# Rebuilding the first stage of a graph-network kernel: 11-column count one-hots from the targets alone, sources turned after them, one long gather per list, the inverse root in a later block

## The edit

- Each one-hot of the high digit of a slot has 11 columns (`HI`) in a field of 32, where it had 32 columns counted from the window's first digit. The buffer is zeroed once, early. Each of a tile's three windows has a row group of its own in PSUM, 32 rows each, and the three are no longer accumulated in one; the copy of the counts and the spreading matrix have 96 rows.
- The count one-hots wait for the targets' gathers alone. The cast of the sources and the copies to `idx` stand behind the one-hots in VectorE's order, the sources' transposes behind the spreading products in TensorE's.
- The nine gathers of 128 elements per list for `run_c` become one of 1152.
- The inverse root (`inverse_root`, four operations on 128x784) moves from the end of `prepare` (and of `count_pass`) to the end of VectorE's program in `gin_first`; `deg` and `sqdeg` live on until there.

```diff
+    HI = WP[0] * T // 16
...
-        iota_hi = sb("iota_hi", [P, W, 32], BF16)
+        iota_hi = sb("iota_hi", [P, W, HI], BF16)
...
                     for g in range(G):
                         pool.indirect_dma_start(run[:, kind, g, :], None, lists[kind],
                                                 bass.IndirectOffsetOnAxis(ap=start_i[:, g:g + 1], axis=0)
-                                                ).then_inc(run_in, 16)
+                                                ).then_inc(targets_in if kind else sources_in, 16)
                 pool.wait_ge(start_ready, 2)
                 for kind in (1, 0):
-                    for k in range(9):
-                        pool.indirect_dma_start(run_c[:, kind, k, :], None, lists[kind],
-                                                bass.IndirectOffsetOnAxis(ap=start_c[0:GB, k:k + 1], axis=0)
-                                                ).then_inc(run_c_in, 16)
+                    pool.indirect_dma_start(run_c[:, kind, :], None, lists[kind],
+                                            bass.IndirectOffsetOnAxis(ap=start_c[0:GB, 0:1], axis=0)
+                                            ).then_inc(run_c_in, 16)
...
                     for w in range(W):
                         j = (s % CT) * W + w
-                        ins = nc.tensor.matmul(bank[k][0:32, at:at + 16], hot_hi[:, u, j, :], hot_lo[:, u, j, :],
-                                               start=w == 0, stop=w == W - 1)
+                        ins = nc.tensor.matmul(bank[k][32 * w:32 * w + 32, at:at + 16], hot_hi[:, u, j, :],
+                                               hot_lo[:, u, j, :], start=True, stop=True)
...
+                for w in range(W):
+                    rows = slice(32 * w, 32 * w + 32)
+                    ins = nc.vector.tensor_scalar(spread[rows, :, :], spread_at[rows, :, :], float(W0[w] - 4 * 32 * w), None,
+                                                  ALU.is_equal)
+                ins.then_inc(d, 1)
+
+                nc.vector.memset(hot_hi[:, :, :, :], 0.0).then_inc(bias_split, 1)
                 dve.wait_ge(near_in, 16 * (G + 1))
...
-                dve.wait_ge(run_in, 16 * 2 * G)
+                dve.wait_ge(targets_in, 16 * G)
                 nc.vector.tensor_tensor(keys[:, :, :], run[:, 1, :, :], wide(base[:, 0:G], P), ALU.subtract).then_inc(d, 1)
-                nc.vector.tensor_copy(srcs[:, :, :], run[:, 0, :, :]).then_inc(srcs_ready, 1)
...
                     nc.vector.tensor_tensor(
-                        hot_hi[:, u, :, :].rearrange("p (s w) a -> p s w a", w=W),
-                        hi_i[:, at].rearrange("p (s w) -> p s w", w=W).unsqueeze(3).to_broadcast([P, CT, W, 32]),
-                        iota_hi[:, :, :].unsqueeze(1).to_broadcast([P, CT, W, 32]), ALU.is_equal).then_inc(hot_ready, 1)
+                        hot_hi[:, u, :, 0:HI], wide(hi_i[:, at], HI),
+                        iota_hi[:, 0, :].unsqueeze(1).to_broadcast([P, CT * W, HI]), ALU.is_equal).then_inc(hot_ready, 1)
...
+                dve.wait_ge(sources_in, 16 * G)
+                nc.vector.tensor_copy(srcs[:, :, :], run[:, 0, :, :]).then_inc(srcs_ready, 1)
+                dve.wait_ge(run_c_in, 16 * 2)
...
-                dve.wait_ge(root_ready, 1)
-                inverse_root(nc, dve, c, deg, sqdeg, rs0, d, 9 + NB + 9)
...
                 run_pipeline(dve, sh, step, -4, S, K)
+                inverse_root(nc, dve, c, c["deg"], c["sqdeg"], rs0, root_step, 0)
```

More of the change, by code:

```diff
@@ L179, in graph_kernel @@
             "rsdeg": sb("rsdeg", [P, sh.S * T]),
+            "deg": sb("deg", [P, sh.S * T]),
+            "sqdeg": sb("sqdeg", [P, sh.S * T]),
             "sp_passed": ctx.enter_context(nc.semaphore("sp_passed")),
@@ L231, in prepare @@
         base_c = sb("base_c", [GB, 9])
-        later = sb("later", [SB, 9])
         row = sb("row", [SB, G + 1])
@@ L238, in prepare @@
         start_i = sb("start_i", [SB, G], I32)
-        starts = sb("starts", [SB, 1])
-        start_c = sb("start_c", [SB, 9], I32)
-        run_c = sb("run_c", [GB, 2, 9, P], I32)
+        start_c = sb("start_c", [SB, 1], I32)
+        run_c = sb("run_c", [GB, 2, 9 * P], I32)
         srcs_c = sb("srcs_c", [GB, 9, P])
@@ L261, in prepare @@
         hot_lo = sb("hot_lo", [P, 2, CT * W, 16], BF16)
[L262 to L267, removed]
+        spread_at = sb("spread_at", [32 * W, 4, P])
+        spread = sb("spread", [32 * W, 4, P], BF16)
+        counts = sb("counts", [32 * W, S, 16], BF16)
         pad_src = sb("pad_src", [1, sh.PAD], I32)
@@ L276, in prepare @@
         first_in, lists_in, weights_in = sem("p_first_in"), sem("p_lists_in"), sem("p_weights_in")
-        near_in, run_in = sem("p_near_in"), sem("p_run_in")
+        near_in, targets_in, sources_in = sem("p_near_in"), sem("p_targets_in"), sem("p_sources_in")
         above_ready, row_ready, start_ready = sem("p_above"), sem("p_row"), sem("p_start")
@@ L313, in _ @@
                                allow_small_or_imprecise_dtypes=True))
-                made(pool.iota(iota_hi[:, :, :], pattern=[[-WP[0] * T // 16, W], [1, 32]], base=0, channel_multiplier=0,
+                made(pool.iota(iota_hi[:, :, :], pattern=[[0, W], [1, HI]], base=0, channel_multiplier=0,
                                allow_small_or_imprecise_dtypes=True))
@@ L323, in _ @@
                                    allow_small_or_imprecise_dtypes=True))
-                made(pool.iota(later[:, :], pattern=[[P, 9]], base=0, channel_multiplier=0,
-                               allow_small_or_imprecise_dtypes=True))
                 pool.wait_ge(consts, n_consts[0])
@@ L398, in _ @@
                     nc.scalar.activation(counts[:, lo:hi, :].rearrange("p s b -> p (s b)"),
-                                         bank[k][0:32, 0:(hi - lo) * 16], ACT.Copy).then_inc(bank_read, 1)
+                                         bank[k][0:32 * W, 0:(hi - lo) * 16], ACT.Copy).then_inc(bank_read, 1)
                 act.wait_ge(deg_ready, NB)
-                nc.scalar.activation(sqdeg[:, :], deg[:, :], ACT.Sqrt).then_inc(root_ready, 1)
+                nc.scalar.activation(c["sqdeg"][:, :], c["deg"][:, :], ACT.Sqrt).then_inc(root_ready, 1)
                 act.wait_ge(bias_in, 16)
@@ L418, in _ @@
                 pe.wait_ge(selected, 1)
[L419 to L424, removed]
                 pe.wait_ge(held_ready, 1)
@@ L448, in _ @@
                     ins.then_inc(spread_done, 1)
+                pe.wait_ge(srcs_ready, 1)
+                for b in range(NB):
+                    for w in range(W):
+                        ins = nc.tensor.matmul(bank[2 + 2 * b][:, w * P:w * P + SB], srcs[:, b * W + w, :],
+                                               c["ident"][0:SB, 0:SB], is_transpose=True, start=True, stop=True)
+                    ins.then_inc(turned, 1)
                 pe.wait_ge(held_c_ready, 1)
@@ L485, in _ @@
                 dve.wait_ge(consts, n_consts[0])
-                nc.vector.tensor_scalar(spread[:, :, :], spread_at[:, :, :], 0.0, None, ALU.is_equal).then_inc(d, 1)
+                for w in range(W):
+                    rows = slice(32 * w, 32 * w + 32)
[3 more added lines that the diff above has]
+                nc.vector.memset(hot_hi[:, :, :, :], 0.0).then_inc(bias_split, 1)
                 dve.wait_ge(near_in, 16 * (G + 1))
@@ L494, in _ @@
                                                op0=ALU.mult, op1=ALU.add).then_inc(start_ready, 1)
[L495 to L498, removed]
+                nc.vector.scalar_tensor_tensor(out=start_c[:, :], in0=row[:, G:G + 1], scalar=float(P),
+                                               in1=within[:, G:G + 1], op0=ALU.mult, op1=ALU.add).then_inc(start_ready, 1)
                 dve.wait_ge(w_split, 1)
                 nc.vector.tensor_tensor(c["w_lo"][:, :], w_all[:, :], f32(c["w_hi"][:, :]), ALU.subtract).then_inc(w_split, 1)
-                dve.wait_ge(run_in, 16 * 2 * G)
+                dve.wait_ge(targets_in, 16 * G)
                 nc.vector.tensor_tensor(keys[:, :, :], run[:, 1, :, :], wide(base[:, 0:G], P), ALU.subtract).then_inc(d, 1)
-                nc.vector.tensor_copy(srcs[:, :, :], run[:, 0, :, :]).then_inc(srcs_ready, 1)
                 dve.wait_ge(d, 5)
@@ L525, in _ @@
                     dve.wait_ge(turned, b + 1)
-                    nc.vector.tensor_copy(from_banks(c["idx"], b), banked(1 + b)).then_inc(d, 1)
-                for b in range(NB):
-                    dve.wait_ge(turned, NB + b + 1)
                     nc.vector.tensor_scalar(from_banks(slot_i, b), banked(4 + b), 1.0, None,
@@ L534, in _ @@
                 dve.wait_ge(slots_ready, NB + 2)
+                dve.wait_ge(bias_split, 6)
                 for k in range(NCH):
@@ L546, in _ @@
                         iota_lo[:, :].unsqueeze(1).to_broadcast([P, CT * W, 16]), ALU.is_equal).then_inc(hot_ready, 1)
[L547 to L550, removed]
+                dve.wait_ge(sources_in, 16 * G)
```

(25 more changed lines are left out.)

## What the kernel has to compute

```python
def _gin_conv(x, edge_index, Wa, ba, Wb, bb):
    src, dst = (edge_index[0], edge_index[1])
    agg = jax.ops.segment_sum(x[src], dst, num_segments=x.shape[0])
    h = x + agg
    h = jnp.maximum(h @ Wa + ba, 0.0)
    return h @ Wb + bb

def _gcn_layer(x, W, b, src, dst, deg_inv_sqrt, n_nodes):
    xw = x @ W
    norm = deg_inv_sqrt[src] * deg_inv_sqrt[dst]
    msg = xw[src] * norm[:, None]
    agg = jax.ops.segment_sum(msg, dst, num_segments=n_nodes)
    return agg + b

# second block: self loops are added, then
deg = jax.ops.segment_sum(jnp.ones_like(src, dtype=x.dtype), dst, num_segments=n_nodes)
deg_inv_sqrt = jnp.where(deg > 0, jax.lax.rsqrt(jnp.maximum(deg, 1.0)), 0.0)

h = jnp.maximum(_layernorm(x, axis=-1), 0.0)
x = x + gin(h)      # _gin_conv, relu, _gin_conv
h = jnp.maximum(_layernorm(x, axis=-1), 0.0)
x = x + gcn(h)      # _gcn_layer, relu, _gcn_layer, relu
```

## Where the time went without the edit

| | before |
|---|---|
| median of three runs | 3880.09 us (3874.7 to 3882.7) |
| the profiled execution, its own time | 3865.48 us |
| span of the profile | 3863.3 us |
| busy: PE / DVE / ACT / POOL | 3603.0 / 3364.9 / 3080.2 / 2213.7 us |
| mean DMA rate | 219 GB/s |

### One profiled run, no edit

One profiled execution on the slowest core, in us unless ns is written; L12 is line 12 of the kernel. 1 busy time (PEld: TensorE's weight loads), 2 busy tenths in 40 slices (PEclk: granted clock), 3 DMA queues, 4 the chain that ended last, 5 costly groups with the idle time before them and its releaser, 6 DMA issues. The chain is left out here.

```text
span 3863.3 us, 101869 instructions
## 1 busy us (share of the span) xinstructions
PE 3603.0 (93%) x24664; PEld 3236.3 (84%) x24764; DVE 3364.9 (87%) x9995; ACT 3080.2 (80%) x7263; POOL 2213.7 (57%) x2520
## 2 busy tenths in 40 slices
PE   2699999999999899999999999997999997999998
PEld 2699999999999788888888888886888886888887
DVE  6899999999999588888888888886888887899998
ACT  0588888888888699999999999997777776677776
POOL 6555555555555344444444444442777776777776
PEclk9999999999999899999999999998999999999999
DMA  1454555555545477878877788785777776899999
GB/s 31 126 163 164 163 164 166 165 165 164 163 163 164 152 244 249 249 251 250 249 248 250 247 250 250 251 248 176 225 228 230 227 228 207 294 318 321 322 320 299
DMA packets 389431, 844.55 MB, mean 219 GB/s; under 512 B 69500, under 2 KB 70913, under 8 KB 389347
## 3 DMA queue, kind: packets, MB, share of 16 engines
q1 hardware_dynamic: 310664, 667.95, 49.9%
q0 software_dynamic: 76448, 174.95, 18.9%
q10 hardware_dynamic: 2266, 1.06, 0.1%
HBM read 535.57 MB, written 308.51 MB: 218 GB/s over the span
## 5 line engine op out<-in xcount | busy, mean ns | idle before, releaser
L1498 POOL DMA_INDIRECT c_gat<-g_rows,c_ix x882 | 881.4, 999 | 339.4 <-issue 218.9
L1253 POOL DMA_INDIRECT b_gat<-h,b_ix x588 | 608.7, 1035 | 273.6 <-POOL b_ix L1250 150.6
L1019 POOL DMA_INDIRECT a_xg<-in_x_dram,a_ix x588 | 591.4, 1006 | 274.5 <-POOL a_ix L1016 150.7
L48 PE MATMUL a_psB<-w_hi,a_at_lo 128*128 128x256 f32 x1568 | 514.1, 328 | 0.7 <-DVE a_at_lo L1080 0.7
L1598 PE MATMUL c_psT<-c_hot,c_gat_lo 128*128 128x480 f32 (+13 forms) x1470 | 485.8, 341 | 0.0
L1598 PE MATMUL c_psT<-c_hot,c_gat_hi 128*128 128x480 f32 (+13 forms) x1470 | 448.9, 325 | 0.0
L49 PE MATMUL a_psB<-w_lo,a_at_hi 128*128 128x256 f32 x1568 | 441.2, 281 | 0.0
L50 PE MATMUL a_psB<-w_hi,a_at_hi 128*128 128x256 f32 x1568 | 440.9, 281 | 0.0
L1607 PE MATMUL c_psZ<-wg,c_sums 128*128 128x128 f32 x3136 | 423.6, 278 | 0.0
L1512 DVE TENSOR_SCALAR c_hot<-iota,key_c 128x480 fp32r<-128x480 f16 (+7 forms) x882 | 403.1, 503 | 12.5 <-PEq L757 12.5
L1607 PEld LDWEIGHTS c_psZ<-wg,c_sums 128*128 128x128 f32 x3136 | 383.2, 192 | 0.0
(11 more groups left out here) (183 smaller groups left out, 10839.1 us busy)
## 6 DMA issues: line engine op xcount, KB each, us to landing
h<-a_hout SPq DMA_DIRECT2D x196, 512.0 KB, 3.1
b_own<-h SPq DMA_DIRECT2D x196, 512.0 KB
c_own<-g_rows SPq DMA_DIRECT2D x392, 256.0 KB
x<-b_xs SPq DMA_DIRECT2D x196, 256.0 KB, 2.0
g_rows<-b_hn SPq DMA_DIRECT2D x196, 256.0 KB, 3.7
g_rows<-c_res SPq DMA_DIRECT2D x196, 256.0 KB
c_xs<-x SPq DMA_DIRECT2D x196, 256.0 KB
a_xg<-in_x_dram SPq DMA_DIRECT2D x195, 256.0 KB, 3.4
```

The source lines that it names most:

```text
L48: nc.tensor.matmul(acc, lo, moving_hi, start=start, stop=False)
L1019: pool.indirect_dma_start(xg[:, r, T + w, :], None, x, bass.IndirectOffsetOnAxis(ap=ix[:, r, w:w + 1], axis=0)).then_inc(gath_loaded[r], 16)
L1253: pool.indirect_dma_start(gat[:, r, w, :], None, h1, bass.IndirectOffsetOnAxis(ap=ix[:, r, w:w + 1], axis=0)).then_inc(gath_loaded[r], 16)
L1498: pool.indirect_dma_start(gat[:, r, w, :], None, g, bass.IndirectOffsetOnAxis(ap=ix[:, r, w:w + 1], axis=0)).then_inc(gath_loaded[r], 16)
```

## On the chip

Change in run time: -0.73%.

| | before | after |
|---|---|---|
| median of four runs | 3881.39 us (3874.7 to 3885.57) | 3851.13 us (3850.25 to 3854.38) |
| ratio, after to before | | 0.9927 (95%: 0.9915 to 0.9938) |
| second comparison | 3875.30 us | 3843.97 us; ratio 0.9918 (0.9897 to 0.9939) |
| span of the profiled execution | 3863.3 us | 3848.6 us |

The account below looks back on a forecast made before the run. VectorE's order in the first stage was taken to bound the kernel where the change acts; 7.6 + 11.8 + 8.0 - 1.9 = 25.5 us saved gave 3854 us, between 3844 and 3865.

Parts of the forecast that it names:

- Keys from the targets alone: First stage, VectorE's wait before the keys: without six source gathers the keys start 7.6 us sooner.
- The sources' cast and the copies moved behind the one-hots: First stage: an estimated 1.3 us leaves the way to the one-hots and comes back behind them; counted as nothing.
- The narrower one-hots: First stage, 14 one-hot pairs: each falls from 2.24 to 1.4 us, TensorE needing 1.29 us; 11.8 us saved.
- The inverse root: Leaves the first stage, saving 8.0 us; fills VectorE's idle time at the end of `gin_first`, charged 1.2 us.
- The zeroing and the two more spreading operations: First stage: they fall into a wait but may slow the gathers there; charged 0.7 us.
- The long gathers: First stage, GpSimd: they take work away that VectorE would now wait for; they save nothing more.
- The way to the other side: Tile passes: 784 steps each lose 0.06 us, 47 us against 25.5, giving 3902 us; slower 0.02.

Follow-up runs that it names:

- second comparison: The changed kernel once more, beside the one with the inverse root put back, on one chip, five rounds: 3843.97 us, ratio to before 0.9918.

## Afterwards

### Why the prediction was right, and the two terms that were mis-sized

**The main cause.** The kernel became 30.3 us faster at the median (3881.39 to 3851.13 us, ratio 0.9927, 0.9915 to 0.9938) because no pass over the tiles starts before the first stage ends, and that stage got 28.75 us shorter: the first pass over the tiles began at 80.70 us and not at 109.45 us. Undoing the parts one at a time showed where this comes from. With all 32 columns of the one-hots written again the first pass began 13.04 us later, with the inverse root put back 8.13 us later, with keys that wait for the sources' gathers too 7.60 us later. The three add up to 28.77 us. The whole kernel's ratio to before shows the first and the third of them (0.9968 and 0.9949, against 0.9927); the inverse root's share is read from the traces alone.

**Keys from the targets alone.** The forecast took 7.6 us, the time of the six sources' gathers, for which the keys would no longer wait. The keys started 7.68 us sooner. Right.

**The sources' cast and the copies moved behind the one-hots.** The forecast counted nothing, as what leaves the way to the one-hots comes back behind them. That way got 0.84 us shorter and the way behind them 0.65 us longer. Right, to 0.2 us.

**The narrower one-hots.** This is the larger of the two terms that were mis-sized, by 1.0 us. The 0.63 us for a high digit's 462 elements held to the hundredth. But the forecast let TensorE's 42 products for each pair of one-hots stay at 1.29 us, and so took 1.4 us for a pair and 11.8 us for the stretch. The change also gave each of a tile's three windows a row group of its own in PSUM, and with it the products took 0.57 us; VectorE alone set the pair, at 1.32 us, and the stretch lost 12.82 us. With the products put back in one row group they took 1.30 us and the pair 1.39 us: the forecast's 1.4 us fits a TensorE that the change had done away with. In one group the products start some 27 ns apart, in three groups three of them start within 8 ns. The Trainium skill, "TensorE: Matmul & The Clock Gate", "Part 3: Packing small matmuls — row/col tiling", says that matmuls with outputs in different groups of 32 PSUM partitions run concurrently, and gives 2.38 times for three of them with 512 columns. The traces here agree: the 42 products with 16 columns became 2.3 times shorter.

**The inverse root.** The forecast took 8.0 us for its leaving and 1.2 us for the end of `gin_first`, where it was to fill VectorE's idle time and lengthen the way to the next block a little. It was 8.06 us, and 1.14 us. In the total the worth of this move is not settled: in one comparison 3843.97 us with the move and 3853.96 us without, against 6.7 us by the traces and with intervals that overlap; in two earlier, separate comparisons the two kernels had the same ratio to before (0.9927 and 0.9925).

**The zeroing and the two more spreading operations.** This is the second mis-sized term. The forecast charged 0.7 us, for gathers that they might slow. One of the early gathers did take longer (1.51 us against 1.37), and VectorE's next operation began 0.26 us later (26.29 against 26.03 us). But the delay was gone before the keys: the first gather of the targets took 2.29 us against 2.54, and the second was issued at 31.59 us against 31.58. So the charge should have been nothing.

**The long gathers.** The forecast gave them no gain of their own but said that VectorE would now wait without them. With nine short gathers per list it waited 5.67 us and the first pass began 5.86 us later. The step held. The wait that I expected before that run, 13 us, did not: it took the gathers' spacing from a trace in which they ran beside longer one-hots.

**The way to the other side.** The forecast feared that the tile passes could each lose a little. `gin_first` took 1203.5 us in both traces of the changed kernel and 1200.4 and 1201.5 us before: the 1.14 us at its end and 1 to 2 us that no run explains. In `gin_second` VectorE's one-hots `b_hot` did become longer (304 to 320 ns each), and the pass did not: 1369.0 and 1369.2 us after, 1370.9 and 1370.1 us before. The other passes show no loss that is the change's: the first `gcn` pass took 592.8 us in one profile of before, 607.8 us in another, and 602.8 to 607.4 us after.

The terms with their measured sizes, 28.75 - 1.14 = 27.6 us, lie in the measured interval of 24 to 33 us; the forecast's 25.5 us does too. It was 2.1 us too small: the two misses, 1.0 and 0.7 us, lie on the same side and did not cancel.

### What to carry to other kernels

A stage that nothing overlaps gives back every microsecond that its longest chain loses, however small its share of the kernel; cost it by the chain's starts, not by the engine's busy time over the whole. When an engine is sped up until another one nearly sets the pace, look at what the same change does to that other one: here the row groups took TensorE out of the way before VectorE reached it. And before two profiles are subtracted, profile one kernel twice: a pass that varies by 15 us between executions can hide half of a gain of 30.

### What the runs showed of the hardware that I had not expected

- Products of 32 rows and 16 columns overlap more on TensorE when their outputs lie in different groups of 32 PSUM partitions: 42 of them took 0.57 us, and 1.30 us in one group, while a single one shows 174 ns in either trace. In one group they start 25 to 28 ns apart, whether or not the next one accumulates on the last; in three groups three start within 8 ns, every 27 ns. The granted clock was 1.00, the level of 2.4 GHz, in both stretches.
- A gather on GpSimd took twice as long beside some one-hots of VectorE as beside others. In the kernel before, the nine source gathers of `run_c` took 1.92 to 1.95 us each beside one-hots of 1.55 and 0.85 us; with short gathers beside the narrow one-hots those that ran beside them took 0.99 to 1.03 us, although VectorE was busy without a gap in both (31.32 of 31.33 us, 18.51 of 18.51). The number of columns alone does not explain it: with all 32 columns written again, the two long gathers took 0.96 and 1.14 us beside one-hots of 1.59 and 0.84 us. What makes the difference was not isolated in a run.
- One gather of 1152 elements per row is issued in about the time of one of 128: 0.97 and 0.99 us against 0.95 to 1.03 us. It lands later, 4.0 and 4.2 us after its issue against 2.5 to 2.6 (medians of short gathers put back into the changed kernel).
- The first `gcn` pass of one and the same kernel took 592.8 us in one execution and 607.8 us in another, at a mean granted clock of 0.991 and 0.992.
